# A Mamba block with a feed-forward layer: GpSimd makes the input term of the scan for two channel groups in one instruction

## The chip, the core and the metric

The kernel runs on one NeuronCore of a Trainium2 chip. The time is device microseconds of one launch, from start to end of the program. Five engines have their own instruction streams and meet only at semaphores: TensorE (PE), VectorE (DVE), ScalarE (ACT), GpSimd (POOL) and SyncE (SP), which issues the DMAs.

## What is computed

The reference is a Mamba block with a residual and a layer norm, then a feed-forward layer with a residual and a layer norm, in float32, for 4 sequences of 1024 rows of 256 columns. Cut to what matters here:

```
u     = silu(causal_conv(x @ in_proj))          # 512 channels, 4 taps
delta = softplus(dt_low @ dt_proj + 2 * bias)   # per row and channel
dA    = exp(delta * A[d, n])                    # n = 16 states
dBu   = (delta * u)[l, d] * B[l, n]
state = dA * state + dBu                        # a scan over the rows l
y     = sum over n of state * C[l, n]
out   = ((y + u * D) * silu(z)) @ out_proj      # then norm, feed-forward, norm
```

The change concerns `dBu`: `du = delta * u`, multiplied by a row of B.

## The kernel before, in words

The 4096 rows are cut into 8 units of 512 rows (L); two units make a sequence. The 512 channels lie on 128 partitions in 4 groups (k = 0 to 3). For a unit there are 16 states times 4 groups, so 64 scans; the program counts them as q = 0 to 63, with n = q // 4 the state and k = q % 4 the group. All engines run through the same double loop over the unit s and q, and each has its own work of position q, written out by hand: tables of positions say at which q the tasks of the next unit (projection, convolution, softplus) and of the finished one (output, norms, feed-forward) are issued. The loop is unrolled, so each engine's order is fixed.

For scan i = 64 s + q:

- ACT makes dA in one of two PSUM banks.
- POOL makes the product `dbu` (line 429) in one of four slots, slot i % 4 of the ring `dbu`, 128 x 512 each. It waits for scan i - 4, which read that slot, and, at k = 0, for the DMA of the row of B, which lies on all partitions in a ring of four rows, `bbc`.
- DVE waits for both and scans (line 676) into `h`. After the scan it does what else stands at q: an `acc` (line 623: adds a transposed state times C, read from PSUM, to the sum of y), a copy of the last columns into `state` (line 685: every fourth q of the even units, which start a sequence), three convolution taps `cv` (line 705, at q = 5, 10 and 16), `u` (line 718, at 13, 16, 21 and 25), `sp_w` (line 726, at 35, 37, 44 and 45), `delta` (line 738, at 50 to 53), and the norms' small operations (`nm` is line 633).
- PE transposes `h`. For states 1, 4, 8 and 11 ("shared" states) ACT makes the product with C and POOL does the addition (line 437), at q = 13 to 16, 25 to 28, 41 to 44 and 53 to 56; DVE has no `acc` at q = 9 to 12, 21 to 24, 37 to 40 and 49 to 52.

POOL also makes `du` of the next unit (line 442, at q = 58, 62, 63 and 0 of the unit itself) and two small powers for each norm (lines 446 and 449), for which it waits for DVE. The last unit has another order (two groups of 256 rows in one product, line 424), and stays as it was. DVE counts scans in `s_scan`, POOL counts finished products in `s_db`.

```
gp.wait_ge(s_scan, i - DB_RING + 1)      # POOL, before product i; DB_RING is 4
dve.wait_ge(s_db, i + 1)                 # DVE, before scan i
```

Of the kernel before, what the change touches and what calls it, by code (L numbers as in the profile page):

```python
# [23 lines left out]
ALU = mybir.AluOpType  # L24
ACT = mybir.ActivationFunctionType

P = 128
# [3 lines left out]
L = 512  # L31
UNITS = BATCH * SEQ // L
LAST = UNITS - 1
KT = DI // P
# [9 lines left out]
B_RING, DB_RING, H_RING = 4, 4, 3  # L44
# [37 lines left out]
def due_prep(s, q, *tasks, first=None):  # L82

    for v in (s, s + 1):
        for c, at in enumerate(first if first and v == 0 else tasks):
            if 0 <= v < UNITS and QS * (s + 1 - v) + q == at:
                return v, c
    return None
# [18 lines left out]
def due_post(s, q, *tasks):  # L107

    return [(w, p, c) for w in (s - 2, s - 1, s) if 0 <= w < UNITS for p in range(2) for c, at in enumerate(tasks)
            if QS * (s - 1 - w) + q == post_start(w, p) + at]  # L110
# [10 lines left out]
def shared(g, j):  # L121

    return g != LAST and j // LT in SHARED


def shared_sums(g, j):

    if g == LAST:
        return LT * len(SHARED) * g
    return LT * (len(SHARED) * g + sum(m < j // LT for m in SHARED)) + (j % LT + 1 if shared(g, j) else 0)  # L130


def own_sums(g, j):

    return QS * g + j + 1 - shared_sums(g, j)


def last_scan(q):

    half, r = divmod(q, QS // 2)  # L140
    return half, r // 2, 2 * (r % 2), q // 2 % 2 * HL


def build(nc, x_d, xT_d, winT_d, convw_d, convb_d, xpT_d, dtT_d, dtb_d, alog_d, dskip_d, woT_d, w1_d, b1_d, w2_d,
# [7 lines left out]
    with ctx:  # L152
        def sb(name, shape):
            return ctx.enter_context(nc.sbuf_tensor(name, shape, F32))
# [4 lines left out]
        def sem(name):  # L159
            return ctx.enter_context(nc.semaphore(name))  # L160
# [31 lines left out]
        du = sb("du", [P, 2, KT, L])  # L192
        ct = sb("ct", [P, 2, LT, NS])

        bbc = sb("bbc", [P, B_RING, L])
        dbu = sb("dbu", [P, DB_RING, L])
# [50 lines left out]
        s_du = sem("s_du")  # L247
# [4 lines left out]
        s_db = sem("s_db")  # L252
        s_scan = sem("s_scan")
# [61 lines left out]
        def has_main(s):  # L315
            return 0 <= s < UNITS
# [72 lines left out]
        @block.gpsimd  # L389
        def _(gp):  # L390
            nc.gpsimd.memset(ident[:], 0.0).then_inc(s_a, 1)

            nc.gpsimd.memset(dtl[:], 2.0).then_inc(s_const, 1)
            nc.gpsimd.memset(one[:], 1.0).then_inc(s_const, 1)
            nc.gpsimd.memset(mhalf[:], -0.5).then_inc(s_const, 1)
            gp.wait_ge(s_a, 1)
            nc.gpsimd.affine_select(out=ident[:], in_=ident[:], compare_op=ALU.not_equal, fill=1.0, base=0,
                                    pattern=[[-1, P]], channel_multiplier=1).then_inc(s_const, 1)

            gp.wait_ge(s_const, 4)  # L400
            gp.wait_ge(s_half, 2)
            for i, c in enumerate(PE_TILES):
                nc.gpsimd.tensor_tensor(diagW[:, i], ident[:].unsqueeze(1).broadcast_to([P, TAPS, P]),
                                        convw[:, c, :].unsqueeze(2).broadcast_to([P, TAPS, P]),
                                        ALU.mult).then_inc(s_const, 1)
            gp.wait_ge(s_load2, LOADS2)
            nc.gpsimd.tensor_tensor(diagD[:], ident[:].unsqueeze(1).broadcast_to([P, KT, P]),
                                    dskip[:].unsqueeze(2).broadcast_to([P, KT, P]), ALU.mult).then_inc(s_const, 1)
            for s in range(-1, UNITS + 2):
                for q in range(QS):  # L410
                    n, k = divmod(q, KT)
                    if has_main(s):
                        i, t = QS * s + q, NS * s + n
                        if k == 0:
                            gp.wait_ge(s_b[t % B_RING], 16 * (t // B_RING + 1))
                        if n == 0:

                            gp.wait_ge(s_du, KT * s + (min(KT, 2 * k + 2) if s == LAST else k + 1))
                        if i >= DB_RING:
                            gp.wait_ge(s_scan, i - DB_RING + 1)  # L420
                        if s == LAST:
                            half, _, c, at = last_scan(q)
                            b_row = bbc[:, t % B_RING, at:at + HL]
                            nc.gpsimd.tensor_tensor(dbu[:, i % DB_RING, :].rearrange("p (a l) -> p a l", a=2),  # L424
                                                    du[:, s % 2, c:c + 2, half * HL:(half + 1) * HL],
                                                    b_row.unsqueeze(1).broadcast_to([P, 2, HL]),
                                                    ALU.mult).then_inc(s_db, 1)
                        else:
                            nc.gpsimd.tensor_tensor(dbu[:, i % DB_RING, :], du[:, s % 2, k, :], bbc[:, t % B_RING, :],  # L429
                                                    ALU.mult).then_inc(s_db, 1)  # L430
                    g, j = divmod(QS * s + q - KT - SHARED_GP, QS)
                    if has_main(g) and shared(g, j):
                        t = j % LT
                        i = shared_sums(g, j)
                        gp.wait_ge(s_prod, i)
                        gp.wait_ge(s_acc, own_sums(g, j - LT))
                        nc.gpsimd.tensor_tensor(acc[:, g % 2, t, :], acc[:, g % 2, t, :], prod[:, (i - 1) % T_RING, :],  # L437
                                                ALU.add).then_inc(s_shared, 1)
                    if (task := due_prep(s, q, *DU_GP)) and task[0]:
                        v, c = task  # L440
                        gp.wait_ge(s_delta, KT * v + c + 1)
                        nc.gpsimd.tensor_tensor(du[:, v % 2, c, :], delta[:, v % 2, c, :], u[:, c, :],
                                                ALU.mult).then_inc(s_du, 1)
                    for w, p, _ in due_post(s, q, POW1_GP):
                        gp.wait_ge(s_var1[p], w + 1)
                        nc.gpsimd.tensor_tensor(rs1[:, p], rs1[:, p], mhalf[:], ALU.pow).then_inc(s_rs1[p], 1)  # L446
                    for w, p, _ in due_post(s, q, POW2_GP):
                        gp.wait_ge(s_var2[p], w + 1)
                        nc.gpsimd.tensor_tensor(rs2[:, p], rs2[:, p], mhalf[:], ALU.pow).then_inc(s_rs2[p], 1)

        @block.scalar
        def _(act):
# [19 lines left out]
            for s in range(-1, UNITS + 2):  # L472
                for q in range(QS):
# [115 lines left out]
                    for w, p, _ in due_post(s, q, T_ACT):  # L589
                        act.wait_ge(s_tp[p], w + 1)  # L590
                        po, _, x1T, _ = buffers(w, p)
                        nc.scalar.activation(x1T.rearrange("p c l -> p (c l)"), po[:, 1, :],
                                             ACT.Copy).then_inc(s_x1T[p], 1)
                    for w, p, f in due_post(s, q, *F1_ACT):
                        act.wait_ge(s_f1[p], 4 * w + f + 1)
                        po, _, _, hid = buffers(w, p)
                        for a in range(2):
                            nc.scalar.activation(hid[:, 2 * f + a, :], po[:, f % 2, a * PW:(a + 1) * PW], ACT.Relu,  # L598
                                                 bias=b1[:, 2 * f + a:2 * f + a + 1]).then_inc(s_hid[p], 1)

        @block.vector
        def _(dve):
# [38 lines left out]
            for s in range(-1, UNITS + 2):  # L641
# [11 lines left out]
                for q in range(QS):  # L653
# [33 lines left out]
                    if s == LAST and q % 2 == 0 and 0 < q <= QS // 2:  # L687

                        _, m, _, at = last_scan(q - 2)
                        dve.wait_ge(s_scan, QS * s + q)  # L690
                        nc.vector.tensor_copy(state[:, KT * m:KT * (m + 1)].unsqueeze(2),
                                              h[:, (NS * s + (q - 2) // KT) % H_RING, :, at + HL - 1:at + HL]).then_inc(
                            s_save, 1)
# [275 lines left out]
```

## Time and profile before

| | us |
|---|---|
| three runs | 1260.94, 1266.84, 1264.41 |
| median | 1264.41 |
| span of the profiled execution | 1263.1 |
| units start at (first scan) | 47.50, 181.85, 328.41, 477.19, 627.80, 775.48, 925.70, 1074.44 |

The profile is one execution; its own time is told by its span, which lies 1.3 us below the median and inside the three runs. The unit from 477.2 to 627.8 is an odd one (without state copies), that from 328.4 to 477.2 an even one; the first seven units hold the changed instructions, 448 of them. POOL and DVE run side by side, so a busy share of one tells nothing of what it does to the other: for that the durations of a DVE operation beside an idle and beside a busy POOL are to be compared.

### The profile page before, as it was taken

Reading aid. Unit: us, or ns where it says so; the run is one execution under the profiler, and the core shown is the slowest. Engines: PE = TensorE matmul, PEld = TensorE weight load, DVE = VectorE, ACT = ScalarE, POOL = GpSimd, SP = SyncE. Lnnn points to the kernel's source line nnn. Section 1 sums busy time; section 2 is a strip of 40 time slices with the busy share of each in tenths; the row PEclk is TensorE's granted clock in tenths of the full one; section 3 lists DMA queues with packets and bytes.
Section 4 is the critical chain, followed back from the end, with each engine's and each line's share of the span. In section 5 each row is a group of like instructions: output and inputs, shape, how many; then the busy total and the mean of one; then the engine's idle time right before and its main releaser. Section 6 shows DMA issues by size and latency. Waiting matters only on the chain.

```text
span 1263.1 us, 15114 instructions
## 1 busy us (share of the span) xinstructions
PE 970.3 (77%) x4448; PEld 694.6 (55%) x4448; DVE 1186.0 (94%) x1543; ACT 723.0 (57%) x1269; POOL 874.1 (69%) x695
## 2 busy tenths in 40 slices
PE   6468666887868788796888878688776978877877
PEld 2334444555636566454654656456654656656665
DVE  3899999999999999999999999999999999999971
ACT  4655735566456755557555665556645675454542
POOL 1578886877678696776967877776767869655520
PEclk9776778898988978898988979889898998879989
DMA  5011111111111120112001121101101111110100
GB/s 181 26 50 44 50 34 42 34 46 49 33 51 44 34 58 26 51 43 59 34 26 51 43 59 34 47 31 50 51 25 34 51 34 59 34 51 26 34 9 17
DMA packets 40485, 55.43 MB, mean 44 GB/s; under 512 B 5186, under 2 KB 23107, under 8 KB 40404
## 3 DMA queue, kind: packets, MB, share of 16 engines
q1 hardware_dynamic: 40404, 54.46, 14.3%
q8 instruction: 37, 0.61, 0.2%
q14 instruction: 44, 0.36, 0.1%
HBM read 49.99 MB, written 4.46 MB: 43 GB/s over the span
## 4 chain that ended last, share of the span: by engine, by line
DVE 47%; PE 23%; issue 19%; POOL 8%; DVEq 1%; ACT 1%; DMA 0%; SPq 0%; POOLq 0%; ACTq 0%
DVE h L676 16%; DVE acc L623 12%; PE po L779 11%; PE hT L796 7%; POOL dbu L429 5%; PE pp L779 5%; DVE h L667 4%; DVE cv L705 4%; POOL acc L437 2%; DVE sp_w L726 2%; DVE delta L738 1%; DVE stats L629 1%; DVE zg L749 1%; DVE state L685 1%; DVE stats L630 1%
## 5 line engine op out<-in xcount | busy, mean ns | idle before, releaser
L429 POOL TENSOR_TENSOR dbu<-du,bbc 128x512 f32<-128x512 f32 x448 | 581.0, 1309 | 212.2 <-DVE h L676 178.0
L796 PE MATMUL hT<-ident,h 128*128 128x128 f32 x2048 | 349.4, 305 | 231.0 <-DVE acc L623 177.7
L490 ACT ACTIVATE dA<-delta,A 128x512 f32<-128x512 f32 x448 | 307.8, 689 | 329.7 <-DVE h L676 328.6
L796 PEld LDWEIGHTS hT<-ident,h 128*128 128x128 f32 x2048 | 260.8, 156 | 350.4 <-DVE h L676 220.1
L676 DVE TENSOR_TENSOR_SCAN h<-dA,dbu 128x512 f32<-128x512 f32 x256 | 307.6, 1209 | 2.6 <-ACT dA L490 2.6
L623 DVE SCALAR_TENSOR_TENSOR acc<-hT,ct,acc 128x512 f32<-128x512 f32 x400 | 290.9, 728 | 11.6 <-PE hT L796 11.5
L676 DVE TENSOR_TENSOR_SCAN h<-dA,state,dbu 128x512 f32<-128x512 f32 x192 | 242.2, 1271 | 0.9 <-ACT dA L490 0.8
L437 POOL TENSOR_TENSOR acc<-acc,prod 128x512 f32<-128x512 f32 x112 | 162.5, 1451 | 0.0
L779 PE MATMUL po<-x1T,w 128*128 128x256 f32 x448 | 122.2, 422 | 0.1
L779 PE MATMUL po<-w,hid 128*128 128x256 f32 x448 | 109.1, 387 | 0.1
L424 POOL TENSOR_TENSOR dbu<-du,bbc 128x512 f32<-128x512 f32 x64 | 80.9, 1274 | 40.9 <-DVE h L667 40.8
L779 PEld LDWEIGHTS po<-x1T,w 128*128 128x128 f32 x448 | 91.2, 214 | 17.8 <-ACT hid L598 5.0
L779 PEld LDWEIGHTS po<-w,hid 128*128 128x128 f32 x448 | 82.1, 192 | 25.8 <-issue 16.4
L779 PE MATMUL pp<-xTz,winT 128*128 128x256 f32 x256 | 83.6, 485 | 16.4 <-DVE delta L730 9.0
L485 ACT ACTIVATE dA<-delta,A 128x256 f32<-128x256 f32 x128 | 55.9, 468 | 61.7 <-DVE h L667 60.0
L667 DVE TENSOR_TENSOR_SCAN h<-dA,state,dbu 128x256 f32<-128x256 f32 x128 | 88.5, 733 | 0.0
L501 ACT ACTIVATE prod<-hT,ct 128x512 f32<-128x512 f32 x112 | 75.3, 672 | 22.6 <-PE hT L796 22.3
L446 POOL TENSOR_TENSOR rs<-rs,mhalf 128x2 f32<-128x2 f32 x16 | 11.2, 698 | 103.1 <-DVE rs L634 103.1
L779 PEld LDWEIGHTS pp<-xTz,winT 128*128 128x128 f32 x256 | 60.0, 246 | 30.8 <-issue 20.7
L705 DVE SCALAR_TENSOR_TENSOR cv<-xs,convw,cv 128x512 f32<-128x512 f32 x63 | 73.6, 1168 | 1.5
L779 PE MATMUL pp<-xT,winT 128*128 128x512 f32 x120 | 69.0, 707 | 6.7 <-DMA convb<-in_conv_b 6.7
L779 PE MATMUL po<-woT,zg 128*128 128x256 f32 x208 | 62.1, 451 | 4.0 <-DVE zg L756 4.0
(124 smaller groups left out, 1113.3 us busy)
## 6 DMA issues: line engine op xcount, KB each, us to landing
bbc<-b_rows SPq DMA_DIRECT2D x128, 256.0 KB, 3.2
xT<-in_xT SPq DMA_DIRECT2D x8, 512.0 KB, 3.9
xTz<-in_xT SPq DMA_DIRECT2D x16, 256.0 KB, 3.2
xres<-in_x SPq DMA_DIRECT2D x16, 256.0 KB, 4.4
out<-y SPq DMA_DIRECT2D x16, 256.0 KB, 2.2
w<-in_w SPq DMA_DIRECT2D x2, 1024.0 KB
winT<-in_winT SPq DMA_DIRECT2D x2, 512.0 KB, 4.6
woT<-in_woT SPq DMA_DIRECT2D x1, 512.0 KB
```

What stands on the lines that cost most here:

```text
L424: nc.gpsimd.tensor_tensor(dbu[:, i % DB_RING, :].rearrange("p (a l) -> p a l", a=2), du[:, s % 2, c:c + 2, half * HL:(half + 1) * HL], b_r ...
L429: nc.gpsimd.tensor_tensor(dbu[:, i % DB_RING, :], du[:, s % 2, k, :], bbc[:, t % B_RING, :], ALU.mult).then_inc(s_db, 1)
L437: nc.gpsimd.tensor_tensor(acc[:, g % 2, t, :], acc[:, g % 2, t, :], prod[:, (i - 1) % T_RING, :], ALU.add).then_inc(s_shared, 1)
L485: step = nc.scalar.activation(dA[i % 2][:, b * HL:(b + 1) * HL], delta[:, s % 2, c + b, half * HL:(half + 1) * HL], ACT.Exp, scale=A[:, c ...
L490: nc.scalar.activation(dA[i % 2][:, :], delta[:, s % 2, k, :], ACT.Exp, scale=A[:, k, n:n + 1]).then_inc(s_da, 1)
L501: nc.scalar.activation(prod[:, (i - 1) % T_RING, :], hT[t % 2][:, :], ACT.Copy, scale=ct[:, g % 2, t, m:m + 1]).then_inc(s_prod, 1)
L623: nc.vector.scalar_tensor_tensor(out=acc[:, g % 2, t, :], in0=hT[t % 2][:, :], scalar=ct[:, g % 2, t, n:n + 1], in1=acc[:, g % 2, t, :], o ...
L667: step = nc.vector.tensor_tensor_scan(h[:, state_no % H_RING, c + b, at:at + HL], dA[i % 2][:, b * HL:(b + 1) * HL], dbu[:, i % DB_RING, b ...
L676: nc.vector.tensor_tensor_scan(h[:, state_no % H_RING, k, :], dA[i % 2][:, :], dbu[:, i % DB_RING, :], 0.0 if first else state[:, KT * n + ...
L705: tap = (nc.vector.scalar_tensor_tensor(out=conv(v, c), in0=xs[:, c, HALO - j:HALO - j + L], scalar=convw[:, c, HALO - j:TAPS - j], in1=co ...
L779: return nc.tensor.matmul(out, lhsT, rhs, start=start, stop=stop)
L796: last = nc.tensor.transpose(hT[t % 2][:, c * P:(c + 1) * P], h[:, (NS * g + m) % H_RING, c, t * P:(t + 1) * P], ident[:])
```

## The change

For all units but the last, POOL makes the products of groups k and k + 1 in one instruction at even k: `du` of both groups times the same row of B, 2 x 512 columns, into two neighbouring slots of the same ring of four. At odd k it does nothing. The instruction waits until both slots have been read (scan i - 3 instead of scan i - 4) and until `du` of both groups is there, and counts two products when it ends.

```diff
                         if n == 0:
 
-                            gp.wait_ge(s_du, KT * s + (min(KT, 2 * k + 2) if s == LAST else k + 1))
-                        if i >= DB_RING:
+                            gp.wait_ge(s_du, KT * s + (min(KT, 2 * k + 2) if s == LAST else min(KT, k + 2)))
+                        if i >= DB_RING and s == LAST:
                             gp.wait_ge(s_scan, i - DB_RING + 1)
+                        elif i >= DB_RING and k % 2 == 0:
+                            gp.wait_ge(s_scan, i - DB_RING + 2)
...
-                        else:
-                            nc.gpsimd.tensor_tensor(dbu[:, i % DB_RING, :], du[:, s % 2, k, :], bbc[:, t % B_RING, :],
-                                                    ALU.mult).then_inc(s_db, 1)
+                        elif k % 2 == 0:
+                            nc.gpsimd.tensor_tensor(dbu[:, i % DB_RING:i % DB_RING + 2, :], du[:, s % 2, k:k + 2, :],
+                                                    bbc[:, t % B_RING, :].unsqueeze(1).broadcast_to([P, 2, L]),
+                                                    ALU.mult).then_inc(s_db, 2)
```

The order of DVE, PE, ACT and SP is the same before and after. On POOL, the first shared state of unit 0 (q = 12 to 17) stood like this before; `dbu` are the products, `acc` the shared additions, and the brackets name the semaphores waited for (s_b3 and s_b0 are the DMA of a row of B):

```order
L429 TENSOR_TENSOR dbu<-du,bbc 128x512 [waits s_scan,s_b3]
L429 TENSOR_TENSOR dbu<-du,bbc 128x512 [waits s_scan]
L437 TENSOR_TENSOR acc<-acc,prod 128x512 [waits s_acc,s_prod]
L429 TENSOR_TENSOR dbu<-du,bbc 128x512 [waits s_scan]
L437 TENSOR_TENSOR acc<-acc,prod 128x512 [waits s_acc,s_prod]
L429 TENSOR_TENSOR dbu<-du,bbc 128x512 [waits s_scan]
L437 TENSOR_TENSOR acc<-acc,prod 128x512 [waits s_acc,s_prod]
L429 TENSOR_TENSOR dbu<-du,bbc 128x512 [waits s_scan,s_b0]
L437 TENSOR_TENSOR acc<-acc,prod 128x512 [waits s_acc,s_prod]
```

And now, on POOL at the same place:

```order
L431 TENSOR_TENSOR dbu<-du,bbc 128x1024 [waits s_scan,s_b3]
L440 TENSOR_TENSOR acc<-acc,prod 128x512 [waits s_acc,s_prod]
L431 TENSOR_TENSOR dbu<-du,bbc 128x1024 [waits s_scan]
L440 TENSOR_TENSOR acc<-acc,prod 128x512 [waits s_acc,s_prod] x2
L431 TENSOR_TENSOR dbu<-du,bbc 128x1024 [waits s_scan,s_b0]
L440 TENSOR_TENSOR acc<-acc,prod 128x512 [waits s_acc,s_prod]
```

Product and addition no longer alternate one to one: the product of q = 15 stands ahead of the addition of q = 14, and two additions follow each other ahead of the pair of q = 16 and 17.

At the seam of two units POOL had this order before (q = 62 of unit 0 to q = 3 of unit 1; `du` is the next unit's, s_du counts it):

```order
L429 TENSOR_TENSOR dbu<-du,bbc 128x512 [waits s_scan]
L442 TENSOR_TENSOR du<-delta,u 128x512 [waits s_delta]
L429 TENSOR_TENSOR dbu<-du,bbc 128x512 [waits s_scan,s_du,s_b0]
L442 TENSOR_TENSOR du<-delta,u 128x512 [waits s_delta]
L429 TENSOR_TENSOR dbu<-du,bbc 128x512 [waits s_scan,s_du] x3
```

And now, on POOL (from the pair of q = 62 and 63 on):

```order
L431 TENSOR_TENSOR dbu<-du,bbc 128x1024 [waits s_scan]
L445 TENSOR_TENSOR du<-delta,u 128x512 [waits s_delta] x2
L431 TENSOR_TENSOR dbu<-du,bbc 128x1024 [waits s_du,s_scan,s_b0]
L445 TENSOR_TENSOR du<-delta,u 128x512 [waits s_delta]
L431 TENSOR_TENSOR dbu<-du,bbc 128x1024 [waits s_du,s_scan]
```

Two `du` now stand together ahead of the unit's first pair, and the last `du` between its first and its second pair.

## Rows read from the trace of the kernel before

**Rows 1.** The page: span, and busy time of the engines (share, instructions).

```profile
span 1263.1 us, 15114 instructions
PE 970.3 (77%) x4448; PEld 694.6 (55%) x4448; DVE 1186.0 (94%) x1543; ACT 723.0 (57%) x1269; POOL 874.1 (69%) x695
```

**Rows 2.** Busy time of each engine in one odd unit (stretch, length, busy us).

```profile
477.20:627.80 150.60, 120.52 (x556) 85.90 (x556) 147.07 (x176) 89.71 (x153) 112.43 (x90) 0.89 0.14 43
```

**Rows 3.** Waits: who waited for whom, us in total, times, longest.

```profile
DVE acc L623 <- PE hT L796: 11.5, 17, 1.4
...
POOL dbu L429 <- DVE h L676: 178.0, 170, 3.9
```

**Rows 4.** DVE's groups by line: busy us, mean ns, idle before.

```profile
L705 DVE SCALAR_TENSOR_TENSOR cv<-xs,convw,cv 128x512 f32<-128x512 f32 x63 | 73.6, 1168 | 1.5
L738 DVE SCALAR_TENSOR_TENSOR delta<-sp_t,ln,delta 128x512 f32<-128x512 f32 x32 | 46.3, 1446 | 2.1 <-ACT sp_t L566 2.1
L718 DVE SCALAR_TENSOR_TENSOR u<-sg,cv 128x512 f32<-128x512 f32 x28 | 28.1, 1005 | 0.0
L726 DVE SCALAR_TENSOR_TENSOR sp_w<-sp_w,sp_t 128x512 f32<-128x512 f32 x32 | 27.9, 871 | 8.3 <-ACT sp_w L559 8.3
L685 DVE COPY state<-h 128x4 f32<-128x4 f32 x64 | 19.7, 309 | 0.0
L633 DVE TENSOR_SCALAR nm<-mv 128x2 f32<-128x2 f32 x32 | 11.9, 372 | 1.1
```

**Rows 5.** The taps of that odd unit: shortest, median, longest ns; first, last start.

```profile
L705 DVE SCALAR_TENSOR_TENSOR cv<-xs,convw,cv x9: 752/1336/1642, 489.2 to 523.2; 128x512 f32<-128x512 f32 x9
```

**Rows 6.** POOL's groups by line, with the same columns.

```profile
L429 POOL TENSOR_TENSOR dbu<-du,bbc 128x512 f32<-128x512 f32 x448 | 581.0, 1309 | 212.2 <-DVE h L676 178.0 <-DVE du L743 33.3
...
L403 POOL TENSOR_TENSOR diagW<-ident,convw 128x512 f32<-128x512 f32 x1 | 1.0, 1038 | 5.3 <-DVE convb L639 5.3
```

**Rows 7.** Timeline, odd unit at q = 5 and 6, DVE: start, us.

```profile
487.39 1.28 DVE L676 TENSOR_TENSOR_SCAN h<-dA,state,dbu 128x512 f32<-128x512 f32 x1
...
489.22 1.34 DVE L705 SCALAR_TENSOR_TENSOR cv<-xs,convw,cv 128x512 f32<-128x512 f32 x1
```

**Rows 8.** The same stretch, POOL.

```profile
488.74 1.27 POOL L429 TENSOR_TENSOR dbu<-du,bbc 128x512 f32<-128x512 f32 x1 [0.50 <-DVE h L676]
```

**Rows 9.** Timeline, odd unit at q = 10: the first tap, all three, POOL beside them.

```profile
502.01 1.27 POOL L429 TENSOR_TENSOR dbu<-du,bbc 128x512 f32<-128x512 f32 x1 [0.50 <-DVE h L676]
...
503.02 0.81 DVE L705 SCALAR_TENSOR_TENSOR cv<-xs,convw,cv 128x512 f32<-128x512 f32 x1
...
503.02 4.15 DVE L705 SCALAR_TENSOR_TENSOR cv<-xs,convw,cv 128x512 f32<-128x512 f32 x3
503.24 1.72 POOL L437 TENSOR_TENSOR acc<-acc,prod 128x512 f32<-128x512 f32 x1
```

**Rows 10.** Timeline, even unit at q = 20: DVE's copy.

```profile
381.64 0.15 DVE L685 COPY state<-h 128x4 f32<-128x4 f32 x1
```

**Rows 11.** The same stretch, POOL.

```profile
380.03 1.27 POOL L429 TENSOR_TENSOR dbu<-du,bbc 128x512 f32<-128x512 f32 x1 [0.50 <-DVE h L676]
```

**Rows 12.** A state copy beside two running products, start of an odd unit.

```profile
476.12 2.51 POOL L429 TENSOR_TENSOR dbu<-du,bbc 128x512 f32<-128x512 f32 x2
...
478.38 0.28 DVE L685 COPY state<-h 128x4 f32<-128x4 f32 x1
```

**Rows 13.** Timeline, odd unit, second shared state: DVE's scans q = 22 to 25.

```profile
533.61 4.80 DVE L676 TENSOR_TENSOR_SCAN h<-dA,state,dbu 128x512 f32<-128x512 f32 x4
```

**Rows 14.** Timeline, odd unit at q = 45 to 48: DVE, and POOL's next instruction.

```profile
583.74 1.27 DVE L676 TENSOR_TENSOR_SCAN h<-dA,state,dbu 128x512 f32<-128x512 f32 x1
...
585.57 0.68 DVE L726 SCALAR_TENSOR_TENSOR sp_w<-sp_w,sp_t 128x512 f32<-128x512 f32 x1
...
590.83 0.70 POOL L446 TENSOR_TENSOR rs<-rs,mhalf 128x2 f32<-128x2 f32 x1 [8.29 <-DVE rs L634]
```

**Rows 15.** Timeline, odd unit at q = 53 and 54: DVE's last delta.

```profile
606.39 1.78 DVE L738 SCALAR_TENSOR_TENSOR delta<-sp_t,ln,delta 128x512 f32<-128x512 f32 x1
```

## The prediction

> **What bounds the kernel now.** First the busy times: DVE 94% of the span, POOL 69% [rows 1], and in the middle units DVE 147.07 of 150.60 us [rows 2]. So a unit lasts as long as DVE's instructions, one after the other, last. Next the waits: DVE has no row in which it waits for POOL; its longest repeated one is 11.5 us for PE, while POOL waits for DVE's scans 170 times, 178.0 us in all [rows 3]. On that reading POOL could be sped up or slowed within its slack and nothing would come of it. But DVE's busy time is itself not fixed, and this is what the reader has to see: some of its operations last longer while POOL runs. One `cv` tap lasts 0.75 us at its shortest and 1.64 at its longest [rows 5]; the three of q = 10 took 4.15 together, and POOL's addition beside them 1.72 instead of 1.27 [rows 9]. The same holds for `u`, `sp_w` and `delta`, which like `cv` read two tiles of SBUF, and for the tiny `state` copies and `nm` [rows 4]; scans and `acc`, which read one of their tiles from PSUM, keep their duration. Their means less their shortest durations (0.75 for `cv` and `delta`, 0.68 for `u` and `sp_w`, 0.14 and 0.17 for `state` and `nm`), times their counts, make some 80 us that DVE loses so. Whoever comes second waits until the other instruction is nearly done.
>
> **How long the pair lasts.** Alone, a product takes 1.27 us, so two cost 2.54 at most [rows 8]. From below: two of the 1.04 us that a product of 512 columns took in the setup [rows 6], 2.08. What a further row of 512 costs, an instruction tells that was held up by a tap and had only its own work left: it ended 1.13 us after the tap (503.02 + 0.81 = 503.83 and 503.24 + 1.72 = 504.96 in [rows 9]). I take 1.27 + 1.13 = 2.4.
>
> The Trainium skill (GPSIMD Engine Reference, section Performance versus the Vector engine) gives 4497 ns for 2048 columns of such an operation; an estimate from this, half of it, is 2.25 us, and by it the sum below would be some 12 us smaller (0.15 at each of its waits).
>
> **The rule for a wait.** In [rows 7, 8] the scan of q = 5 ended at 488.67, POOL began at 488.74, the tap at 489.22; it lasted 1.34, so it ended 0.55 after POOL and had waited until 0.14 before POOL's end. A copy ends 0.03 after POOL's end (478.63 and 478.66 in [rows 12]). Now the pair: it is released by the end of an odd scan, runs for 2.4 us, and the next comes only after the next odd scan. So a DVE operation of these kinds behind an odd scan meets a POOL instruction with up to 2.3 us to go; behind an even scan it finds the pair near its end, and of several in a row only the first one or two wait, as POOL has no second pair to do.
>
> **The parts, per unit** (after less before), each walked forward along the timeline with this rule, in the odd unit of [rows 2] and in the even one ahead of it; the row named is that of the first wait:
> - Taps at q = 5: POOL's instruction would end at 488.74 + 2.4 = 491.14, the first tap at 491.69 instead of 490.56: +1.1.
> - Taps at q = 10: the first tap meets the pair begun at 502.01, and ends at 504.96 instead of 503.83: +1.1; the second waits for an addition as now; the third is free, as the next pair needs scan 11: -0.9. Together +0.2.
> - Taps at q = 16, behind an even scan: now 0.4 to 0.7 and 0.9 of waiting, then none: -1.4.
> - `u`: -0.25 over the four.
> - `sp_w`: q = 35 +0.7; q = 44 +0.5; q = 45 the largest: its scan ended at 585.01, the tile is wanted at 585.57, where POOL is idle now because it is ahead and waits for the norm until 590.83 [rows 14]. The pair of q = 48 is not ahead; it starts at 585.1 and ends at 587.5: +1.5 (with 0.3 off for a late start). Sum +2.7.
> - `nm` at q = 38 loses its wait of 1.07 (the mean of 32 is 372 ns, the short ones 170 [rows 4]); the one at q = 14 meets an addition in odd units: -0.7.
> - `delta` at q = 50 to 53: the last one, now 1.78 [rows 15], meets the pair of q = 56 from its start, +1.0; the others -0.4. Sum +0.6.
>
> That makes +2.25, for seven units 16 us.
> - State copies, 16 in each of the four even units. The copy of [rows 10] starts at 381.64, lasts 0.15 and meets nothing, as POOL's product ended at 381.30 [rows 11]. The pair would end at 380.03 + 2.4 = 382.43, so the copy ends at 382.46: +0.67. From the mean now, 309 ns, 0.16 is waiting already [rows 4]. Some 5 copies stand so (+0.5 each), 6 where the pair is over by then (0), and 5 in or behind a shared state, where additions push the pair back until it starts just ahead of the copy; these wait between 0.67 and the whole 2.4, and I put +1.0 each, nearer to the row seen. 7.4 per unit, 29 us in all. The ends: 3.5 per unit with a pair of 2.08 us, 15 if all five wait the whole pair, so 14 and 60.
> - The ring. Between shared additions DVE runs four scans in 4.80 us [rows 13], POOL then has a pair and two additions for every two scans, 2.4 + 2 x 1.23 = 4.9 (two products end to end take 2.51 [rows 12], the second 1.23). In the steady part the pair is ready 1.8 us ahead of its scan (two scans with their `acc` take 3.66, the third's start 0.6 more, the pair 2.4), and this is used up once, in the second shared state: the pair of q = 28 comes about 1.1 us late in odd units (in even ones the copy has waited already): 3 us. In the other three shared states norms, `sp_w` and `delta` hold DVE longer.
>
> What costs nothing: at the seam two `du` stand ahead of the first pair, which ends 2.4 + 2 x 1.23 + 2.4 = 7.3 us after scan 59, while the next unit's first scan starts 8.1 us after it (four spacings of 1.83, an `acc`, a copy); without those 0.8 us of cover the second `du` would cost up to 0.5 us in each of six seams; the rows of B come free as early as before, in steps of two.
>
> **Sum.** 16 + 29 + 3 = 48 us on the span of 1263.1, 1311; with the 1.3 us to the median 1312. Some 82 waits hang on the pair's end (6 in each of seven units, 10 copies in each of four); a pair of 2.54 us lengthens each by 0.14, 11 us in all. With this and the copies' ends the forecast's own range is 1285 to 1342.
>
> The Trainium skill (SBUF — State Buffer, section Who interferes with whom) says that the pair of ports which VectorE shares with GpSimd is locked by whoever starts first for the whole instruction, and that the other fully blocks. By this rule a longer GpSimd instruction is a longer wait, as forecast; taken to POOL's very end it would add 0.14 us to the waits that are not copies, some 6 us. The trace shows the end 0.14 early with 512 columns and nothing of 1024.
>
> **The rivals.**
> - The wait is not for the instruction but for its row of 512 columns: the pair is two runs, and a DVE operation slips in between. Then each wait is what it is now, the pushed-back ones cancel against the freed ones, and the ring costs 3: 1260 to 1270. For it: no row here shows a wait longer than 1.1 us. Against it: no row could, as no POOL instruction is longer. 0.11.
> - Faster: the pair is short. The copies are free if it lasts less than 1.6 us (381.64 - 380.03), and then the taps at q = 16, the third at q = 10 and `nm` give back 1.4 + 0.9 + 1.1 per unit, the copies 0.16 each: 24 + 10 us, about 1235. It decides below 1.7 us; against it stands 1.13 us per further row of 512. At 2.08 us it would still be slower. A milder form is that freed serial waits outweigh the longer single ones. 0.09.
> - The ring starves DVE: a pair of 2.54 us and additions that find `prod` late take 1.2 us in every pair of all four shared states, 4 x 2 x 7 x 1.2 = 67 us at most; with half of it and the waits above, 1345 to 1375. Against it: POOL has 31% of idle time, and DVE's own norms and taps stand in these stretches. 0.10.
>
> **Chances.** The forecast 0.70. A change of 0.5% (6.3 us) is about the least that this kernel's measurement tells from none. Faster 0.09; same 0.12 (the first rival and the edge of the forecast); slower 0.79. The range that leaves out no more than 2 in 10 goes from the first rival, 1264, to the lower part of the third, 1350.
>
> **What would show it.** POOL's products as 224 of about 2.4 us, and wait rows of POOL for scans shorter in total. DVE's busy time up by 40 to 50 us with the same instructions: the mean of the copies from 309 to about 750 ns, `sp_w` from 871 to about 1500, first taps of q = 5 at 2.4 us, taps of q = 16 at 0.75; scans and `acc` unchanged. A new row of DVE's scan waiting for POOL of some 3 us, not 30. I am wrong if `cv`, `sp_w` and copies keep their means (the lock goes by rows), if the pair lasts under 1.9 us, or if that new wait row is the main loss.

## The result

Four runs of the changed kernel took 1334.22 to 1337.28 us, median 1334.67, against 1264.26 before: a ratio of 1.0559, interval 1.0539 to 1.0579. It is 70 us slower, 22 more than forecast and inside the range.

The page of the changed kernel, its first lines (span; busy time, share, instructions):

```profile
span 1333.2 us, 15003 instructions
...
PE 977.3 (73%) x4448; PEld 698.5 (52%) x4448; DVE 1252.9 (94%) x1543; ACT 726.4 (54%) x1269; POOL 828.7 (62%) x471
```

Against [rows 1] POOL has less to do (45 us) and DVE more: 66.9 us with the same 1543 instructions. So the time did not go into a wait between instructions; DVE's instructions themselves last longer. Which ones, its groups by line show, in the columns of [rows 4]:

```profile
L708 DVE SCALAR_TENSOR_TENSOR cv<-xs,convw,cv 128x512 f32<-128x512 f32 x63 | 74.8, 1188 | 1.5
L688 DVE COPY state<-h 128x4 f32<-128x4 f32 x64 | 64.6, 1010 | 0.0
L741 DVE SCALAR_TENSOR_TENSOR delta<-sp_t,ln,delta 128x512 f32<-128x512 f32 x32 | 52.9, 1653 | 2.1 <-ACT sp_t L569 2.1
L729 DVE SCALAR_TENSOR_TENSOR sp_w<-sp_w,sp_t 128x512 f32<-128x512 f32 x32 | 45.7, 1427 | 8.3 <-ACT sp_w L562 8.3
L721 DVE SCALAR_TENSOR_TENSOR u<-sg,cv 128x512 f32<-128x512 f32 x28 | 26.7, 954 | 0.0
...
L636 DVE TENSOR_SCALAR nm<-mv 128x2 f32<-128x2 f32 x32 | 8.2, 258 | 1.1
```

The copies of four columns, 64 of them, went from 19.7 to 64.6 us, `sp_w` from 27.9 to 45.7, `delta` from 46.3 to 52.9; `cv` gained about as much as it lost (+1.2), `u` and `nm` got shorter by 1.4 and 3.7. Scans and `acc` kept their means.

POOL's groups, with the columns of [rows 6], and the one line of L431 by itself (shortest, median, longest ns):

```profile
L431 POOL TENSOR_TENSOR dbu<-du,bbc 128x1024 f32<-128x1024 f32 x224 | 538.0, 2402 | 362.8 <-DVE h L679 325.7 <-DVE du L746 35.8 <-POOL du L445 1.4
```

```profile
L431 POOL TENSOR_TENSOR dbu<-du,bbc x224: 2332/2358/2818, 43.1 to 1137.0; 128x1024 f32<-128x1024 f32 x112
```

A pair takes 2.36 us, 0.18 less than two products of 1.27. And the waits, with the columns of [rows 3]:

```profile
POOL dbu L431 <- DVE h L679: 325.7, 160, 7.3
...
DVE h L679 <- POOL dbu L431: 1.2, 2, 0.9
```

POOL waits for scans almost twice as long as before, and DVE hardly ever for a product: POOL is not the bound, and yet it sets DVE's pace, and not through a semaphore.

The place of [rows 7, 8], q = 5 of an odd unit: the timeline of DVE, then that of POOL.

```profile
522.89 1.27 DVE L679 TENSOR_TENSOR_SCAN h<-dA,state,dbu 128x512 f32<-128x512 f32 x1
...
524.72 2.51 DVE L708 SCALAR_TENSOR_TENSOR cv<-xs,convw,cv 128x512 f32<-128x512 f32 x1
...
524.33 2.35 POOL L431 TENSOR_TENSOR dbu<-du,bbc 128x1024 f32<-128x1024 f32 x1 [2.04 <-DVE h L679]
```

The scan ends at 524.16, the pair begins, and the tap issued at 524.72 ends at 527.23, 0.55 us after POOL's end at 526.68: the same 0.55 as before, behind an instruction that is 1.1 us longer. The same at the places of [rows 14], q = 45, and of [rows 15], q = 53, where DVE's operation ends 0.56 and 0.55 us after the pair; DVE, then POOL:

```profile
622.18 2.51 DVE L729 SCALAR_TENSOR_TENSOR sp_w<-sp_w,sp_t 128x512 f32<-128x512 f32 x1
...
621.78 2.35 POOL L431 TENSOR_TENSOR dbu<-du,bbc 128x1024 f32<-128x1024 f32 x1 [2.63 <-DVE h L679]
...
644.69 2.85 DVE L741 SCALAR_TENSOR_TENSOR delta<-sp_t,ln,delta 128x512 f32<-128x512 f32 x1
...
644.65 2.34 POOL L431 TENSOR_TENSOR dbu<-du,bbc 128x1024 f32<-128x1024 f32 x1
```

And two copies of an even unit, at q = 20 (the place of [rows 10, 11]) and at q = 24, each with POOL's instruction beside it:

```profile
405.98 0.83 DVE L688 COPY state<-h 128x4 f32<-128x4 f32 x1
...
404.43 2.36 POOL L431 TENSOR_TENSOR dbu<-du,bbc 128x1024 f32<-128x1024 f32 x1 [1.16 <-DVE h L679]
...
412.62 2.34 DVE L688 COPY state<-h 128x4 f32<-128x4 f32 x1
...
412.59 2.34 POOL L431 TENSOR_TENSOR dbu<-du,bbc 128x1024 f32<-128x1024 f32 x1
```

The first waits for the rest of a pair, the second for nearly the whole of one: behind a shared addition the pair starts 0.03 us ahead of the copy.

### The profile page after: what moved, and what is told of

Its sections match the earlier page's. It is cut to its first block, busy times and chain, and to the rows that moved or that the text cites. A ratio compares the mean times of both kernels' runs of the same rounds, so it can differ in the third digit from the quotient of the medians.

```text
span 1333.2 us, 15003 instructions
## 1 busy us (share of the span) xinstructions
PE 977.3 (73%) x4448; PEld 698.5 (52%) x4448; DVE 1252.9 (94%) x1543; ACT 726.4 (54%) x1269; POOL 828.7 (62%) x471
## 4 chain that ended last, share of the span: by engine, by line
DVE 29%; POOL 11%; issue 11%; PE 8%; ACT 1%; DVEq 1%; POOLq 0%; ACTq 0%
DVE h L679 10%; POOL dbu L431 9%; DVE acc L626 6%; PE po L782 5%; DVE h L670 4%; DVE cv L708 3%; PE hT L799 2%; POOL acc L440 2%; DVE sp_w L729 2%; PE pp L782 1%; DVE stats L632 1%; DVE state L688 1%; DVE stats L633 1%; DVE zg L752 1%; DVE x L774 1%
## 5 line engine op out<-in xcount | busy, mean ns | idle before, releaser
L431 POOL TENSOR_TENSOR dbu<-du,bbc 128x1024 f32<-128x1024 f32 x224 | 538.0, 2402 | 362.8 <-DVE h L679 325.7
L799 PE MATMUL hT<-ident,h 128*128 128x128 f32 x2048 | 345.9, 302 | 269.3 <-DVE acc L626 213.8
L799 PEld LDWEIGHTS hT<-ident,h 128*128 128x128 f32 x2048 | 257.6, 155 | 387.9 <-DVE h L679 224.1
L440 POOL TENSOR_TENSOR acc<-acc,prod 128x512 f32<-128x512 f32 x112 | 156.3, 1406 | 0.0
L782 PE MATMUL pp<-xTz,winT 128*128 128x256 f32 x256 | 91.4, 520 | 20.4 <-DVE zg L752 13.1
L426 POOL TENSOR_TENSOR dbu<-du,bbc 128x512 f32<-128x512 f32 x64 | 80.9, 1275 | 38.9 <-DVE h L670 38.8
L782 PEld LDWEIGHTS pp<-xTz,winT 128*128 128x128 f32 x256 | 65.4, 268 | 36.9 <-issue 24.5
L708 DVE SCALAR_TENSOR_TENSOR cv<-xs,convw,cv 128x512 f32<-128x512 f32 x63 | 74.8, 1188 | 1.5
L688 DVE COPY state<-h 128x4 f32<-128x4 f32 x64 | 64.6, 1010 | 0.0
L782 PE MATMUL po<-woT,zg 128*128 128x256 f32 x208 | 56.0, 417 | 3.8 <-DVE zg L759 3.8
```

The costliest lines, as they stand in the source:

```text
L431: nc.gpsimd.tensor_tensor(dbu[:, i % DB_RING:i % DB_RING + 2, :], du[:, s % 2, k:k + 2, :], bbc[:, t % B_RING, :].unsqueeze(1).broadcast_t ...
L708: tap = (nc.vector.scalar_tensor_tensor(out=conv(v, c), in0=xs[:, c, HALO - j:HALO - j + L], scalar=convw[:, c, HALO - j:TAPS - j], in1=co ...
L782: return nc.tensor.matmul(out, lhsT, rhs, start=start, stop=stop)
L799: last = nc.tensor.transpose(hT[t % 2][:, c * P:(c + 1) * P], h[:, (NS * g + m) % H_RING, c, t * P:(t + 1) * P], ident[:])
```

## The experiments

All were timed in three rounds beside the kernel before; ratios are to it, with their intervals. The theory: DVE operations with two inputs in SBUF, and the small copies, wait for the POOL instruction that runs; a pair is longer (length), and it puts the second product where it meets other operations (place). The rivals: the ring of four is too short for pairs; or only one of the two parts counts.

**Two products of 512, where the pair stood.**

```diff
-                            nc.gpsimd.tensor_tensor(dbu[:, i % DB_RING:i % DB_RING + 2, :], du[:, s % 2, k:k + 2, :],
...
+                            for b in range(2):
+                                nc.gpsimd.tensor_tensor(dbu[:, i % DB_RING + b, :], du[:, s % 2, k + b, :],
+                                                        bbc[:, t % B_RING, :], ALU.mult).then_inc(s_db, 1)
```

> The wait and the place of the pair are kept (both products at even k, once scan i-3 is done), but they are two instructions of 512 columns. Theory: the loss has two parts, the length of one GpSimd instruction (a DVE operation that comes second waits until it is nearly done) and the place (both products run behind an odd scan, so the second is still running when the state copy comes). Then operations that start soon after the odd scan wait for one product only: sp_w back from 1427 ns to about 900, first tap of q = 5 from 2.5 us to about 1.35, last delta to about 1.8; the copies still meet the second product and stay near 1000 ns. Time about 1305 to 1318 us. Rival length alone: everything back, copies near 310 ns, about 1264. Rival place alone (the ring freed two slots at a time): sp_w and taps stay as with the pair, about 1335.

Measured: 1286.27 us, 1.0161 (1.0142 to 1.0179). The groups by line, DVE:

```profile
L741 DVE SCALAR_TENSOR_TENSOR delta<-sp_t,ln,delta 128x512 f32<-128x512 f32 x32 | 44.1, 1377 | 2.1 <-ACT sp_t L569 2.1
L688 DVE COPY state<-h 128x4 f32<-128x4 f32 x64 | 37.5, 585 | 0.0
L729 DVE SCALAR_TENSOR_TENSOR sp_w<-sp_w,sp_t 128x512 f32<-128x512 f32 x32 | 32.9, 1028 | 8.4 <-ACT sp_w L562 8.4
```

This lies below the expected range. Both parts count, in another proportion than expected: length 48 us of the 70, place 21. Away from the shared states a copy costs what it cost with the pair (0.92 us at q = 20 against 0.83; it meets the second of two products, 389.18 to 390.44). At q = 12, 24, 44 and 52, in or behind the shared states, it waits 0 to 0.3 us instead of 1.0 to 2.2, as it meets a product that is nearly done or none. My figure for the copies (near 1000 ns) left that out. "Length alone" (1264) and "place alone" (1335) both fall.

**The pair for groups 0 and 1 only.**

```diff
-                        elif i >= DB_RING and k % 2 == 0:
+                        elif i >= DB_RING and k == 0:
                             gp.wait_ge(s_scan, i - DB_RING + 2)
+                        elif i >= DB_RING and k // 2 != 0:
+                            gp.wait_ge(s_scan, i - DB_RING + 1)
...
-                        elif k % 2 == 0:
+                        elif k == 0:
...
+                        elif k // 2 != 0:
+                            nc.gpsimd.tensor_tensor(dbu[:, i % DB_RING, :], du[:, s % 2, k, :], bbc[:, t % B_RING, :],
+                                                    ALU.mult).then_inc(s_db, 1)
```

> Only groups 0 and 1 are made as a pair; groups 2 and 3 are two products of 512 as before. Theory: the pair now runs behind the scan of k = 1 and during that of k = 2, where no copy stands; the product of k = 2 is made right behind the pair, that of k = 3 behind the scan of k = 3 and is over before the copy. So copies back to about 300 to 400 ns (-40 us), while sp_w of q = 45, the first tap of q = 5 and the last delta, which stand behind a scan of k = 1, keep their long waits. About 1285 us. Rival, a dose of the pair wherever it stands: half of 70 us, about 1299, with copies near 650 ns.

Measured: 1316.84 us, 1.0402 (1.0378 to 1.0426). The copies fell to 534 ns, as expected in direction, and `sp_w` of q = 45, the first tap of q = 5 and the last `delta` kept their 2.5 us. But the time came out 32 us above what was expected: against the change, `u` went from 954 to 1270 ns, `cv` from 1188 to 1287, `delta` from 1653 to 1740. The `u` of q = 13 waited 1.8 us in every unit: here the pair of q = 16 and 17 starts right behind the scan of q = 13, where with all pairs two shared additions stood first. DVE and POOL there:

```profile
382.68 2.50 DVE L726 SCALAR_TENSOR_TENSOR u<-sg,cv 128x512 f32<-128x512 f32 x1
...
382.28 2.36 POOL L433 TENSOR_TENSOR dbu<-du,bbc 128x1024 f32<-128x1024 f32 x1
```

My 1285 counted what the copies give back and not what meets the moved instructions instead. Against the kernel before, DVE's busy time rose by 47.9 us, the span by 52.5.

**The pair for groups 2 and 3 only** (the same edit with k == 2).

> The counterpart of the run with the pair of groups 0 and 1: only groups 2 and 3 are made as a pair, groups 0 and 1 as two products of 512. Theory: the pair runs behind the scan of k = 3 and during that of k = 0 of the next state, where the state copies stand: they wait 0.7 us where the pair goes undisturbed and more behind a shared state, 28 to 45 us in all against 10 before; the operations behind scans of k = 1 (taps of q = 5, sp_w of q = 45, the last delta) keep about their waits of before. 1285 to 1305 us, most of the loss in the copies. Rival, what a pair costs depends only on being a pair: 1316 as with groups 0 and 1. Rival, the two halves of the change add up to the whole: 70 - 52, so 1283.

Measured: 1293.5 us, 1.0226 (1.02 to 1.0251). Most of the loss is in the copies, as the theory has it:

```profile
L713 DVE SCALAR_TENSOR_TENSOR cv<-xs,convw,cv 128x512 f32<-128x512 f32 x63 | 64.2, 1019 | 1.5
L693 DVE COPY state<-h 128x4 f32<-128x4 f32 x64 | 60.0, 937 | 0.0
L734 DVE SCALAR_TENSOR_TENSOR sp_w<-sp_w,sp_t 128x512 f32<-128x512 f32 x32 | 41.4, 1294 | 8.5 <-ACT sp_w L567 8.5
```

The copies last 60.0 us, more than the 28 to 45 expected, and `sp_w`, which I had not counted, 13.5 us more than before: at q = 44 the pair starts ahead of it, and it lasts up to 2.65 us. The first tap of q = 5, `sp_w` of q = 45 and the last `delta` kept their times of before, as expected. That the time still came out right is in part luck: `cv` (64.2 us against 73.6), `delta` and `nm` went below their times before and gave 22 us back. Of `cv`, the third tap of q = 10 and, in even units, the second of q = 16 last 0.75 us instead of 1.64, as no POOL instruction ran beside them. The rival "a pair is a pair" (1316) falls, and so does the sum of the halves (1283): 28 and 51 make 9 us more than the 70, and they are made of different operations.

**Copies on ScalarE, with the pairs.** ACT takes the copy into `state`, and DVE waits for it before it overwrites `h`.

```diff
+                    if has_main(g) and k == 0 and g % 2 == 0:
+                        act.wait_ge(s_scan, QS * g + KT * (m + 1))
+                        nc.scalar.activation(state[:, KT * m:KT * (m + 1)].unsqueeze(2),
+                                             h[:, (NS * g + m) % H_RING, :, L - 1:L], ACT.Copy).then_inc(s_save, 1)
...
+                            if k == 0 and old_g % 2 == 0:
+                                dve.wait_ge(s_save, NS * (old_g // 2) + old_m + 1)
...
```

> The changed kernel with the 64 state copies of the even units on ScalarE instead of VectorE. Theory: the 64.6 us that they last on DVE go, nothing waits for them in their place, and the other waits stay (sp_w near 1400 ns, delta near 1650): 1270 to 1280 us. Rival: the copies only soak up a wait that would then turn up elsewhere (DVE waiting for the pair, or the next operations waiting for POOL): less than 30 us come back, 1305 or more.

Measured: 1300.34 us, 1.0267 (1.0249 to 1.0285): 34 us came back of 64.6, between the two expectations. The copies had overlapped their neighbours on DVE by 0.08 us each (5 us of the 64.6); `sp_w` went up by 5.0 and `delta` by 1.2; and DVE's waits for the next dA rose from 2.8 us to

```profile
DVE h L687 <- ACT dA L493: 12.1, 20, 1.0
```

So a part of the time came back as other waits. That DVE arrives earlier at what it then waits for is the likely reason, and no run shows it by itself.

**The same, one position later.**

```diff
-                    if has_main(g) and k == 0 and g % 2 == 0:
+                    if has_main(g) and k == 1 and g % 2 == 0:
```

> The changed kernel with the state copies on ScalarE as in the run before, but one position later (k = 1, where the scan that it waits for has ended), so that the copy does not hold up the next dA. Theory: of the 64.6 us of the copies, 34 came back there, 9 of the rest was DVE waiting for dA behind the copy on ScalarE; without that 1287 to 1293. Rival: the scan's waits for dA have another cause, 1298 to 1302.

Measured: 1297.97 us, 1.0262 (1.0247 to 1.0277), at the lower edge of the rival's figure: the waits for dA stayed at 8.9 us, so the place of the copy on ACT was not their main cause. Nearly all stand at q = 28 and q = 44, ahead of the scan; what makes dA late there is left open.

**Six slots** (and three rows of B instead of four, to make room).

```diff
-B_RING, DB_RING, H_RING = 4, 4, 3
+B_RING, DB_RING, H_RING = 3, 6, 3
```

> The changed kernel with six slots in the ring of products instead of four (and three rows of B instead of four, to make room). Theory: DVE did not wait for products (1.2 us in all), and with six slots the pair is still released by the end of an odd scan, only two scans further back; so the copies and taps meet it as before: 1325 to 1336 us. Rival, the ring of four is too short for pairs: most of the 70 us comes back, 1264 to 1290.

Measured: 1329.12 us, 1.0496 (1.0473 to 1.0519). The ring is not the cause. The waits only moved: `cv` 1498 ns, `u` 1228, the copies 743, DVE's busy time 1254.5 us.

**Halves: two of 256 columns for every product of the kernel before.**

```diff
+                            for b in range(2):
+                                part = nc.gpsimd.tensor_tensor(dbu[:, i % DB_RING, b * HL:(b + 1) * HL],
...
+                            part.then_inc(s_db, 1)
...
```

> The kernel before with every product of the first seven units made by two instructions of 256 columns instead of one of 512. The wait and the place stay; only the length of one GpSimd instruction is halved (and its fixed part is paid twice, about 1.5 us for a product instead of 1.27). Theory that a DVE operation waits for the running instruction only: the second and third taps wait 0.4 instead of 0.89, the deltas 0.5 instead of 1.04, and of the 81 us that DVE's operations lose before, some 30 come back: 1230 to 1245 us. Rival, POOL's busy time decides how often DVE is hit and POOL now has 18% more of it: 1262 to 1280.

Measured: 1279.47 us, 1.0112 (1.009 to 1.0133), the rival's figure, but not for its reason alone. The two-input operations did what the theory says (`delta` 1446 to 1052 ns, `cv` 1168 to 1088, `u` 1005 to 872). Three kinds of small operation did the opposite: the norm's `rs` rose from 160 to 376 ns, three copies of the convolution's halo to over 4 us, and the copies of the state to 535 ns in the mean, nearly all of it in five that lasted 3.1 to 3.6 us. DVE and POOL at the start of a unit:

```profile
327.27 4.29 DVE L655 COPY xs<-xs 128x12 f32<-128x12 f32 x1
...
327.38 4.15 POOL L430 TENSOR_TENSOR dbu<-du,bbc 128x256 f32<-128x256 f32 x6
```

The copy ends 0.03 us after the sixth short product, when POOL's queue has run dry. So the rule "it waits for the running instruction" fails for copies between short instructions in a row. A two-input operation does get in: the first tap of q = 5 in an odd unit, DVE and POOL:

```profile
496.33 0.79 DVE L708 SCALAR_TENSOR_TENSOR cv<-xs,convw,cv 128x512 f32<-128x512 f32 x1
...
495.85 1.86 POOL L430 TENSOR_TENSOR dbu<-du,bbc 128x256 f32<-128x256 f32 x2 [0.36 <-DVE h L679]
```

The tap ends at 497.12, the two products at 497.71: the second was held up and lasted 1.18 us instead of 0.73. Why the copy does not get in is left open.

**Copies on ScalarE, kernel before** (k == 1, as above).

> The kernel before with the state copies on ScalarE, at k = 1. Here they last 19.7 us on DVE, 10 of them waiting. Theory: 15 to 20 us come back, 1245 to 1250. Rival: freed time goes to longer waits of the operations behind, less than 8 us: above 1257.

Measured: 1251.42 us, 0.9892 (0.987 to 0.9913): 13 us, somewhat less than expected.

**Halves and copies on ScalarE.**

> Both: the kernel before with products of two times 256 columns and the copies on ScalarE at k = 1. If the two act apart, their gains add up, less the waiting of the copies that is counted in both: 1215 to 1230 us. Rival as for the halves: 1245 to 1265.

Measured: 1253.61 us, 0.992 (0.99 to 0.994), the rival's figure. Against the copies on ScalarE alone, the two-input operations and `nm` gave back 21.5 us in sum; the halo's copies (12.7 us more) and `rs` (3.5 more) took most of that, and DVE's wait of `acc` for PE (17.5 us against 12.8) the rest.

**All small copies on ScalarE, with halves.**

```diff
+                    nc.scalar.activation(xs[:, :, 0:HALO], xs[:, :, L:L + HALO], ACT.Copy).then_inc(s_halo, 1)
...
-                        nc.vector.tensor_copy(xs[:, :, 0:HALO], xs[:, :, L:L + HALO]).then_inc(s_halo, 1)
...
```

> The kernel with products of two times 256 columns and the state copies on ScalarE, and the three copies of the convolution's halo (xs, 128 x 12) on ScalarE as well. With halves these three lasted 3.4 us on average on DVE, 13.6 us with the fourth, because a copy does not get in between GpSimd's short instructions in a row. Theory: 10 to 12 us come back, 1241 to 1245, below both the kernel before and that with the copies alone (1251). Rival: the same wait falls on the next operation (the first scans, nm, rs): 1250 to 1254.

Measured: 1237.86 us, 0.9781 (0.9762 to 0.98), a little below what was expected and 2.2% below the kernel before. A part of the wait did fall on the next operation, as the rival has it: `rs` went from 8.6 to 12.0 us. POOL and ACT do more than before, DVE less:

```profile
PE 959.2 (78%) x4448; PEld 685.3 (55%) x4448; DVE 1154.0 (93%) x1475; ACT 730.4 (59%) x1337; POOL 948.3 (77%) x1143
```

and on ACT the copies have become, by line:

```profile
L505 ACT ACTIVATE state<-h 128x4 f32<-128x4 f32 x64 | 12.3, 193 | 0.0
...
L482 ACT ACTIVATE xs<-xs 128x12 f32<-128x12 f32 x4 | 0.8, 202 | 0.0
```

What ties the runs together is DVE's busy time, with the scans' and `acc`'s durations the same in all of them. The runs that left DVE its 1543 instructions:

| kernel | span | DVE busy | span, after less before | DVE busy, after less before |
|---|---|---|---|---|
| before | 1263.1 | 1186.0 | | |
| halves | 1273.7 | 1191.2 | 10.6 | 5.2 |
| two of 512 in the pair's place | 1284.0 | 1206.0 | 20.9 | 20.0 |
| pair of groups 2, 3 | 1292.9 | 1218.0 | 29.8 | 32.0 |
| pair of groups 0, 1 | 1315.6 | 1233.9 | 52.5 | 47.9 |
| the change, six slots | 1329.0 | 1254.5 | 65.9 | 68.5 |
| the change | 1333.2 | 1252.9 | 70.1 | 66.9 |

In each, the lost time is within 6 us what DVE's operations lasted longer. For the halves that is only half of it: the rest is DVE's wait of `acc` for PE (16.9 us against 11.5).

## Why the prediction held, and where it was mis-sized

- **DVE is the bound, and its busy time is not fixed.** Held: 66.9 of the 70.1 us are longer DVE instructions (40 to 50 were named).
- **The pair lasts 2.4 us.** Held: mean 2.40, undisturbed 2.36. The estimate of 2.25 from the figure of the Trainium skill (GPSIMD Engine Reference, section Performance versus the Vector engine) is 0.1 below; the measurement decides.
- **The rule for a wait.** Held for the pair: 0.55 us from POOL's end to the tap's end as before, and the copy of q = 20 ends 0.02 us after POOL (406.79 and 406.81). One thing was off by 0.1: a pair starts 0.17 us after the scan's end (524.16 and 524.33), where a product had started 0.07 after.
- **The other parts**, for seven units, forecast and measured: `cv` -0.7 and +1.2; `u` -1.8 and -1.4; `sp_w` +18.9 and +17.8; `nm` -4.9 and -3.7; `delta` +4.2 and +6.6. Sum 16 and 20.5. That `sp_w` agrees so well is in part luck: q = 35 gave +6.0 (4.9 forecast), q = 45 +12.1 (10.5), but q = 44 -0.4 instead of +3.5. In odd units it lasts 0.5 us longer, as forecast; in even units the copy that stands ahead of it takes the wait, and `sp_w` loses the 0.5 that it waited before.
- **State copies: the term that was mis-sized.** Forecast +29 us, measured 64.6 - 19.7 = 44.9. The five steady ones per even unit were right (0.67 and 0.69 us of waiting; 10.1 us in four units, 10 forecast). The five at or behind shared states were put at +1.0 each, 20 us; there are six of them, at q = 12, 16, 24, 28, 44 and 52, and they wait 1.35, 0.70, 2.19, 1.02, 2.19 and 1.04 us, 29.2 more than before in the four units. So one of the six stood among the copies counted as free, and the last of a unit too: it falls behind the seam and went from 0.12 to 1.3 us in three units (3.6). Unit 0's at q = 4, 8 and 40 wait as well (2.3). The text had the reason (the pair starts just ahead of the copy) and its bound (the whole pair), and its +1.0 was not far from the mean of the six, 1.2; the larger part of the miss, some 10 of 16 us, is copies that it took for free.
- **The ring.** Forecast 3 us of waiting for products, measured 1.2, of which 0.9 at q = 28 of an odd unit, the place named; six slots change little. Held.
- **The rivals.** That the pair lets operations in after 512 columns: fell, single waits of 2.2 us. That the pair is short: fell, 2.36 us. That freed waits outweigh the longer ones: they are there (9.3 us at the taps of q = 16, 6.5 at `nm` of q = 38) and too few. That the ring starves DVE: fell, 1.2 us.
- The Trainium skill (SBUF — State Buffer, section Who interferes with whom) says that whoever issues first has the shared ports for the whole instruction, and that the other fully blocks. With products of 512 and 1024 columns the trace agrees, within 0.14 us. With 256 in a row a copy waited for six instructions; there the measurement decides.

## What to carry to other kernels

Where VectorE is the bound, read its operations' durations beside a busy and an idle GpSimd before merging GpSimd's instructions: the 45 us that GpSimd, which had idle time anyway, saved here cost VectorE 66.9 us in longer waits of the two-input operations and copies that met it. Tiny VectorE copies between SBUF tiles lost most here (44.9 of 66.9 us), and ScalarE, busy for 54% of the span, took them for 0.2 us each; 34 of their 64.6 us came back. Count which operation stands behind which release, since one that is issued just behind the start of a GpSimd instruction can wait for nearly its whole length (2.2 of 2.34 us here).

## What was not expected of the hardware

- A copy of 12 columns on DVE lasted 4.29 us beside six GpSimd products of 256 columns that followed each other at 0.69 us, each of 0.75, while a two-input operation got in between two of them. Between products of 512 columns at 1.23 us a copy still got in after the running one: that of [rows 12] ended at 478.66, and the next product had begun at 478.60.
- Halving the products costs GpSimd 16% (672.2 against 581.0 us), so a fixed part of about 0.2 us each; pairing them saves 7% (538.0).
- In the seven arrangements of the table DVE's busy time varied from 1186 to 1254 us, with its 1543 instructions unchanged.
